# A graph attention layer and soft mixture of experts on one core: rows of dst numbers by DMA in place of TensorE's products

## The chip, the cores and the metric

The kernel runs on 1 core of one Trainium2 chip, as one launch. The metric is the device time in microseconds (us), less is better; the median of several runs is compared.

## The reference

x is 10000 x 768, float32; src and dst are 10000 node numbers each, sorted by dst. Two residual layers follow each other (the second, a soft mixture of 64 small networks, is far from the change):

```python
hh = layernorm(x).reshape(n, 12, 64)
ft = einsum('nhd,ed->nhe', hh, W_fc)
e  = leaky_relu(a1[src] + a2[dst])            # a1, a2: ft times attn_l, attn_r, per head
m  = segment_max(e, dst);  ee = exp(e - m[dst])
alpha = ee / segment_sum(ee, dst)[dst]
agg = segment_sum(alpha[:, :, None] * ft[src], dst)
x1 = x + relu(einsum('nhd,ed->nhe', hh, W_res) + agg)
out = x1 + soft_moe(layernorm(x1))
```

## The kernel before

Five instruction streams (SP, GpSimd, TensorE, ScalarE, VectorE) are written by hand and tied by semaphores; each engine works in the order of its program. The stages are: statistics and node rows of all 79 node tiles (to about 207 us), the **edge stage** (to about 412 us), a short stage that joins sums over tile borders, the node stage (to about 860 us), the experts' weights, and the final mix.

The edge stage walks over 80 tiles of 128 edges, in 20 groups of EG = 4. What a tile needs:

- GpSimd gathers the source nodes' rows (xg, 128 rows of 792 floats) by an indirect DMA, line 591, into a ring of 16 tiles, and reissues when VectorE is done with a slot (e_vv). The last 8 gathers of the table of dst values (tga) stand in the same queue behind group 3's.
- `same` (line 1392, VectorE, once a group): a 128 x 128 matrix a tile that is 1 where two edges have the same dst. It compares the tile's dst numbers down the partitions (dst_f) with the same numbers along a row, which must stand on every partition. That row comes from TensorE: dst_rows(n) multiplies a column of the identity, broadcast to 128 columns, with e_dstf (80 x 128, all dst numbers), four products into PSUM bank 7 (line 766), and counts e_row.
- VectorE also makes logits (sc, lk), running maxima by scans (pmax, smax, dif), one-hot tables for a histogram (hot_lo, hot_hi), and the scaled rows vv (line 1423, one a tile).
- TensorE: logits_out (line 774), weights_back (791, 792), histogram (780), weight_sums (800) once a group, and tile_sums (810, 811), `same` times vv, once a tile.
- ScalarE copies each tile's sums from PSUM to zo (a ring of 4), and waits first for the DMA that stored that slot before. SP stores zo to seg_rows (line 457), 396 KB each; a store is issued when ScalarE has counted e_z for its tile.

In iteration n (tiles t0 to t0 + 3) VectorE runs this order, so that the next group's preparation lies between this group's scaled rows:

```python
scaled_row(t0)
logits_of_group(n + 1); same_of_group(n + 1)
scaled_row(t0 + 1); maxima_of_group(n + 1)
scaled_row(t0 + 2); hot_of_group(n + 1)
scaled_row(t0 + 3); normalise_weights(n + 1)      # waits for weight_sums, line 800
```

TensorE's order in the same iteration is tile_sums(t0), logits_out(n+1), tile_sums(t0+1), dst_rows(n+2), weights_back(n+1), tile_sums(t0+2), histogram(n+1), weight_sums(n+1), tile_sums(t0+3). ScalarE's is rows_out(t0), exponentials(n+1), rows_out(t0+1), weights_and_maxima(n+1), rows_out(t0+2), sums_of_weights(n+1), rows_out(t0+3).

SP loads the first six tiles of x for the node stage (xn, line 447, 384 KB each) before its loop over the stores of the edge stage.

Of the kernel before, what the change touches and what calls it, by code (L numbers as in the profile page):

```python
# [23 lines left out]
I32 = mybir.dt.int32  # L24
# [3 lines left out]
P = 128  # L28
# [46 lines left out]
def build(nc, x, src, dst, w_cat, w_fc, attn, slots, scale, w1, b1, w2, b2, norm_w, out):  # L75
    N, D = x.shape
    H, DH = attn.shape[1] // 2, w_fc.shape[0]
    S, _, F = w1.shape
    FULL, TAIL = N // P, N % P
    NT = FULL + 1  # L80
    C = D // P
    ET = 80
    EG = 4
    GROUPS = ET // EG
# [24 lines left out]

    node_rows = nc.dram_tensor("node_rows", (N, WIDE), F32).ap()  # L110
    node_table = nc.dram_tensor("node_table", (N, TAB), F32).ap()
    seg_rows = nc.dram_tensor("seg_rows", (ET * P, ROW), F32).ap()
    x1_dram = nc.dram_tensor("x1_dram", (N, D), F32).ap()

    ctx = ExitStack()
    with ctx:
        def sb(name, shape, dt=F32):
            return ctx.enter_context(nc.sbuf_tensor(name, shape, dt))

        def sem(name):  # L120
            return ctx.enter_context(nc.semaphore(name))


        ident = sb("ident", [P, P])
# [30 lines left out]
        e_dstf = sb("e_dstf", [ET, P])  # L155
# [9 lines left out]
        def scratch(name, shape, dt=F32):  # L165
            return ph.enter_context(nc.sbuf_tensor(name, shape, dt))
# [12 lines left out]
        e_dst = scratch("e_dst", [ET, P], I32)  # L179
# [27 lines left out]

        ph = ExitStack()
        sc = scratch("sc", [P, EG, H])
        lk = scratch("lk", [P, EG, H])  # L210
        flagx = scratch("flagx", [P, ET, H])
        flagT = scratch("flagT", [EG * H, GROUPS, P + 1])
# [11 lines left out]
        same = scratch("same", [P, 2, EG, P])  # L224
# [76 lines left out]
        def bank(b, n=512, at=0):  # L301
            return ps[:, b * 512 + at:b * 512 + at + n]


        def sems(names):
            return [sem(n) for n in names.split()]

        s_in, s_edge_in, s_edge_pad, s_ident, s_pool, s_need, s_zero = sems("s_in s_edge_in s_edge_pad s_ident s_pool s_need s_zero")
# [5 lines left out]
            "a_bn a_mv a_ve a_rstd a_hh a_mr a_tr a_ev a_att a_row a_tab a_out")  # L314
        a_st = [sem(f"a_st_{i}") for i in range(NU)]

        e_tab = [sem(f"e_tab_{i}") for i in range(4)]
        e_x = [sem(f"e_x_{i}") for i in range(4)]
        e_out = [sem(f"e_out_{i}") for i in range(4)]
# [1 line left out]
        e_ft, e_flag_ev = sems("e_ft e_flag_ev")  # L321
        e_exp, e_back, e_em, e_hist, e_hot, e_init = sems(
            "e_exp e_back e_em e_hist e_hot e_init")
        e_vv, e_row, e_same, e_mm, e_z, e_lm, e_l, e_rl, e_al, go = sems("e_vv e_row e_same e_mm e_z e_lm e_l e_rl e_al go")
        b_in, b_ff, b_fix, b_dve, b_pe, b_act = sems("b_in b_ff b_fix b_dve b_pe b_act")

        n_x = [sem(f"n_x_{i}") for i in range(NU)]
# [42 lines left out]
        def w_slot(load):  # L370
            k = load % RING
            return wr[:, k, :] if k < RS else wr2[:, k - RS, :]
# [4 lines left out]
        def out_group(t):  # L377
            return t % XO // OG
# [29 lines left out]
        def _(sp):  # L408
# [16 lines left out]
            sp.dma_start(slots_sb[:, :], slots[:, :]).then_inc(s_in, 16)  # L425
            sp.dma_start(scale_sb[:, :], scale.rearrange("(s a) -> s a", a=1)).then_inc(s_in, 16)
            sp.dma_start(wn[:, :], norm_w.partition_broadcast(P)).then_inc(s_in, 16)


            def store_row(st):  # L430
# [15 lines left out]
            for t in range(NU):  # L446
                sp.dma_start(xn[:, t, :], x[t * P:(t + 1) * P, :]).then_inc(n_x[t], 16)

            ahead = (GROUPS - 1) * EG
            for t in range(ET):  # L450
                if t == ahead:
                    for j in range(4):
                        sp.wait_ge(e_out[j], 16 * (ahead // 4))
                    sp.dma_start(rr[0:ahead, :], seg_rows.rearrange("(k p) r -> k p r", p=P)[0:ahead, P - 1, :])\
                        .then_inc(b_in, 16)
                sp.wait_ge(e_z, t + 1)
                sp.dma_start(seg_rows[t * P:(t + 1) * P, :], zo[:, t % 4, :]).then_inc(e_out[t % 4], 16)
                if t >= ahead:
                    sp.dma_start(rr[t:t + 1, :], zo[P - 1:P, t % 4, :]).then_inc(b_in, 16)
# [67 lines left out]
            for i in range(XO // OG):  # L527
                last = max(t for t in range(NT) if out_group(t) == i)
# [178 lines left out]
        def _(pe):  # L707
            mm, tr = nc.tensor.matmul, nc.tensor.transpose
# [7 lines left out]
            for i, m in enumerate((e_srcf, e_dstf, e_flag)):  # L716
                last = tr(bank(7, ET, i * ET), m[:, :], ident[0:ET, 0:ET])
# [5 lines left out]
               start=True, stop=True).then_inc(s_pe, 1)  # L723
            pe.wait_ge(s_copies, 11)
            pe.wait_ge(s_dve, 16)
            for c in range(C):
                last = tr(bank(7, S, c * S), slots_sq[:, c * P:(c + 1) * P], ident[0:S, 0:S])
# [29 lines left out]

            pe.wait_ge(a_tab, NT)

            def dst_rows(n):  # L760

                if n >= 1:
                    pe.wait_ge(e_same, n)
                for j in range(EG):
                    t = n * EG + j
                    last = mm(bank(7, P, j * P), ident[0:ET, t:t + 1].broadcast_to([ET, P]), e_dstf[:, :],
                              start=True, stop=True)
                last.then_inc(e_row, 1)

            def logits_out(n):  # L770
                pe.wait_ge(e_lk, n + 1)
                if n >= 1:
                    pe.wait_ge(e_dif, n)
                tr(ps[0:EG * H, 4 * 512:4 * 512 + P], lk[:, :, :].rearrange("p k h -> p (k h)"), ident[:, :])\
                    .then_inc(e_tr, 1)
# [8 lines left out]
            def weights_back(n):  # L784

                pe.wait_ge(e_exp, n + 1)
                pe.wait_ge(e_sm, n + 1)
                if n >= 1:
                    pe.wait_ge(e_lm, 2 * n)
                    pe.wait_ge(e_rl, n)  # L790
                tr(bank(5, EG * H), eeT[:, :], ident[0:EG * H, 0:EG * H])
                tr(bank(5, EG * H, EG * H), smax[:, :], ident[0:EG * H, 0:EG * H]).then_inc(e_back, 1)
# [22 lines left out]
            for n in range(GROUPS):  # L815
                last = tr(ps[0:EG * H, n * P:(n + 1) * P],
                          flagx[:, n * EG:(n + 1) * EG, :].rearrange("p k h -> p (k h)"), ident[:, :])
            last.then_inc(e_ft, 1)
            dst_rows(0)
            pe.wait_ge(e_flag_ev, 1)  # L820
            logits_out(0)
            dst_rows(1)
            weights_back(0)
            histogram(0)
            weight_sums(0)
            for n in range(GROUPS):
                t0, more = n * EG, n + 1 < GROUPS
                tile_sums(t0)
                if more:
                    logits_out(n + 1)  # L830
                tile_sums(t0 + 1)
                if n + 2 < GROUPS:
                    dst_rows(n + 2)
                if more:
                    weights_back(n + 1)
                tile_sums(t0 + 2)
                if more:
                    histogram(n + 1)
                    weight_sums(n + 1)
                tile_sums(t0 + 3)  # L840
# [100 lines left out]
            for i in range(2):  # L941
                last = tr(ps[0:ET, W_AT + i * H:W_AT + (i + 1) * H], m_exp[:, i * ET:(i + 1) * ET], ident[0:H, 0:H])
# [21 lines left out]
            for c in range(C):  # L964
                last = tr(ps[0:S, c * P:(c + 1) * P], ysum[:, c:HD:C], ident[:, :])
# [3 lines left out]
            for n in range(QUADS):  # L969
                pe.wait_ge(*w_landed(n))  # L970
                pe.wait_ge(f_win, n + 1)
                for c in range(C):
                    for j in range(G):
                        last = mm(ps[j * GR:(j + 1) * GR, j * 512:j * 512 + F], yw[:, n % 2, j, c, :],  # L974
                                  w_slot(n)[:, j * C * F + c * F:j * C * F + (c + 1) * F],
                                  start=(n == 0 and c == 0), stop=(n == QUADS - 1 and c == C - 1))
# [6 lines left out]
            for n in range(QUADS):  # L983
                pe.wait_ge(*w_landed(QUADS + n))
                for at, width in ((0, 512), (512, D - 512)):
                    for b in range(G * F // 32):
                        j, q, r = b // 3, b // 4, b % 4
                        rows = slice(r * 32, (r + 1) * 32)
                        last = mm(ps[j * GR:(j + 1) * GR, 2 * r * 512 + at:2 * r * 512 + at + width],  # L989
                                  hz[rows, q, n * GR:(n + 1) * GR],  # L990
                                  w_slot(QUADS + n)[rows, q * D + at:q * D + at + width],
                                  start=(n == 0), stop=(n == QUADS - 1))
# [259 lines left out]
        def _(dve):  # L1252
            v = nc.vector
# [132 lines left out]

            def same_of_group(n):
                t0 = n * EG
                dve.wait_ge(e_row, n + 1)
                if n >= 2:  # L1390
                    dve.wait_ge(e_mm, (n - 1) * EG)
                v.tensor_tensor(same[:, n % 2, :, :], bank(7).rearrange("p (k e) -> p k e", k=EG),
                                dst_f[:, t0:t0 + EG].unsqueeze(2).broadcast_to([P, EG, P]), ALU.is_equal)\
                    .then_inc(e_same, 1)

# [230 lines left out]
            for b in range(G * F // 32):  # L1626
                j, m, q, r = b // 3, b % 3, b // 4, b % 4
                last = v.tensor_copy(
                    hz[r * 32:(r + 1) * 32, q, :].rearrange("p (n k) -> p n k", k=GR + 1)[:, :, 0:QUADS + 1:QUADS],
                    ps[m * 32:(m + 1) * 32, 4 * 512 + j * GR:4 * 512 + j * GR + QUADS].unsqueeze(2)  # L1630
                    .broadcast_to([32, QUADS, 2]))
            link(last)

            for j in range(G):
                rows, r = slice(j * GR, (j + 1) * GR), 3 - j
                last = v.tensor_copy(ps[rows, 2 * r * 512:2 * r * 512 + D], zeros[rows, 0, 0:1].broadcast_to([GR, D]))
# [52 lines left out]
```

## Time and profile before

| | |
|---|---|
| median of 3 runs | 1104.02 us (1100.56 to 1105.85) |
| profiled execution | 1102.62 us |
| its span, first to last instruction | 1100.8 us |
| TensorE, VectorE, ScalarE, GpSimd busy | 84%, 76%, 52%, 39% |

In the rows below an engine's name is PE (TensorE; PEld its weight loads), DVE (VectorE), ACT (ScalarE), POOL (GpSimd) or SP; L766 is line 766. Busy times are in us, the DMA share is the mean busy share of the core's 16 DMA engines, and the granted clock is a share of TensorE's full 2.4 GHz. "DMA to landing" runs from a transfer's issue to its completion.

### The profile page before, as it was taken

What the parts mean: (1) busy time and instruction counts of PE and PEld (TensorE: products, weight loads), DVE (VectorE), ACT (ScalarE), POOL (GpSimd) and SP (SyncE); (2) the same over time, 40 slices, a digit from 0 to 9 for tenths busy, and PEclk for the clock granted to TensorE, in tenths of its full rate; (3) what the DMA queues carried; (4) which work ended last, traced back from release to release, by engine and by line L of the source; (5) the groups of instructions that cost most, each with busy time, mean ns of one, the idle gap of its engine ahead of it and who ended that gap; (6) DMA issues with size and microseconds to landing.
All of it is one profiled execution on the core that took longest, in us unless ns stands there. A gap on an engine that the chain in (4) does not pass through costs nothing.

```text
span 1100.8 us, 24871 instructions
## 1 busy us (share of the span) xinstructions
PE 921.0 (84%) x7741; PEld 739.3 (67%) x7741; DVE 831.6 (76%) x1695; ACT 567.3 (52%) x1124; POOL 426.9 (39%) x594
## 2 busy tenths in 40 slices
PE   1999999677999993669999999999999667597777
PEld 0999999554556552668888888888888455354444
DVE  5888888366788872759999999999999585475545
ACT  1778888533455551346676667666676223022111
POOL 1155552388865401525554455544554240000000
PEclk9999999879999995879999999999999878899888
DMA  4899999778999945956665565555554499999999
GB/s 137 283 363 365 363 367 357 250 293 310 372 392 366 363 191 202 334 212 213 201 201 196 185 205 193 175 197 186 183 190 150 146 364 401 400 358 414 415 414 379
DMA packets 121776, 310.59 MB, mean 282 GB/s; under 512 B 25920, under 2 KB 27356, under 8 KB 121722
## 3 DMA queue, kind: packets, MB, share of 16 engines
q1 hardware_dynamic: 76762, 205.36, 50.1%
q0 software_dynamic: 15488, 51.24, 14.5%
q10 hardware_dynamic: 29472, 53.29, 13.6%
q8 instruction: 30, 0.49, 0.2%
q14 instruction: 24, 0.20, 0.0%
HBM read 197.55 MB, written 127.09 MB: 295 GB/s over the span
## 4 chain that ended last, share of the span: by engine, by line
DVE 28%; PE 11%; issue 10%; DMA 6%; ACTq 2%; DVEq 1%; ACT 1%; POOL 1%; POOLq 0%; SPq 0%
DVE gat L1551 7%; DVE x L1554 7%; PE ps L1006 4%; DMA out<-xo 3%; DVE bnn L1556 3%; PE ps L989 3%; DVE uu L1568 2%; DVE bnn L1557 2%; PE ps L974 2%; ACTq L1247 2%; DMA xo<-x_dram 2%; DVE mvn L1562 1%; DVE gmax L1518 1%; DMA xn<-x 1%; DVE pg L1534 1%
## 5 line engine op out<-in xcount | busy, mean ns | idle before, releaser
L897 PE MATMUL ps<-wres,hnT 128*128 128x128 f32 x948 | 122.5, 280 | 12.2 <-DVE gat L1551 11.3
L571 POOL DMA_INDIRECT tga<-node_table,dst_i x80 | 87.8, 1097 | 114.5 <-DMA node_table<-table 72.9
L591 POOL DMA_INDIRECT xg<-node_rows,src_i x80 | 105.5, 1318 | 57.5 <-DVE vv L1423 30.0
L897 PEld LDWEIGHTS ps<-wres,hnT 128*128 128x128 f32 x948 | 115.5, 197 | 12.8 <-issue 11.7
L740 PE MATMUL ps<-wfc,haT 128*128 128x132 f32 x948 | 121.5, 278 | 0.4 <-ACT table L1026 0.4
L1661 DVE TENSOR_TENSOR xo<-ps,xo 128x768 f32<-128x768 f32 x79 | 75.5, 957 | 57.8 <-PE ps L1006 50.7
L860 PE MATMUL ps<-slT,uT 128*128 128x64 f32 x948 | 116.0, 273 | 0.9 <-ACT uT L1026 0.9
L611 POOL DMA_INDIRECT agg<-seg_rows,ixn x80 | 87.4, 1093 | 71.6 <-POOL ixn L605 62.1
L740 PEld LDWEIGHTS ps<-wfc,haT 128*128 128x128 f32 x948 | 113.8, 192 | 0.9 <-issue 0.6
L860 PEld LDWEIGHTS ps<-slT,uT 128*128 128x128 f32 x948 | 113.3, 194 | 1.2 <-ACT uT L1026 1.1
L810 PE MATMUL ps<-vv,same 128*128 128x512 f32 x160 | 91.5, 654 | 13.6 <-DVE vv L1423 13.3
L1026 ACT ACTIVATE hnT<-ps 128x768 f32<-128x768 f32 x79 | 64.0, 810 | 74.0 <-PE ps L851 74.0
L1026 ACT ACTIVATE uT<-ps 128x768 f32<-128x768 f32 x79 | 63.6, 805 | 71.6 <-PE ps L903 71.6
L1026 ACT ACTIVATE exT<-ps 128x256 bf16<-128x256 f32 x79 | 29.1, 383 | 131.0 <-PE ps L1017 94.2
L1551 DVE SCALAR_TENSOR_TENSOR gat<-agg,has_edge,ps 128x768 f32<-128x768 f32 x79 | 79.6, 1008 | 14.8 <-DMA agg<-seg_rows,ixn 8.9
L1166 ACT ACTIVATE hn<-xn,table 128x768 f32<-128x768 f32 x80 | 81.4, 1018 | 13.1 <-DMA xn<-x 13.0
L1026 ACT ACTIVATE zo<-ps 128x768 f32<-128x768 f32 x80 | 64.6, 807 | 45.8 <-PE ps L811 44.6
L1568 DVE SCALAR_TENSOR_TENSOR uu<-x,mvn,wn 128x768 f32<-128x768 f32 x79 | 80.2, 1015 | 5.8 <-PE ps L887 0.3
L1006 PE MATMUL ps<-y_a,exT 128*128 128x512 bf16 (+1 forms) x158 | 57.3, 363 | 30.9 <-ACT exT L1026 23.4
L750 PE MATMUL ps<-ident,ha 128*128 128x128 f32 x474 | 69.8, 284 | 12.2 <-DVE ha L1336 11.6
L1554 DVE SCALAR_TENSOR_TENSOR x<-gat,xn 128x768 f32<-128x768 f32 x79 | 75.7, 958 | 2.7
L851 PE MATMUL ps<-ident,hn 128*128 128x128 f32 x474 | 68.1, 281 | 11.0 <-ACT uT L1026 10.7
(254 smaller groups left out, 1976.4 us busy)
## 6 DMA issues: line engine op xcount, KB each, us to landing
wr<-w SPq DMA_DIRECT2D x32, 1152.0 KB, 12.4
seg_rows<-zo SPq DMA_DIRECT2D x80, 396.0 KB, 5.6
node_rows<-frow SPq DMA_DIRECT2D x78, 396.0 KB
xn<-x SPq DMA_DIRECT2D x79, 384.0 KB, 3.4
xa<-x ACTq DMA_DIRECT2D x78, 384.0 KB, 4.8
x_dram<-x SPq DMA_DIRECT2D x78, 384.0 KB, 2.5
out<-xo SPq DMA_DIRECT2D x78, 384.0 KB, 11.6
xo<-x_dram ACTq DMA_DIRECT2D x54, 384.0 KB, 13.2
```

What stands on the lines that cost most here:

```text
L571: g.indirect_dma_start(out=tga[:, k, :], out_offset=None, in_=node_table[:, :], in_offset=bass.IndirectOffsetOnAxis(ap=dst_i[:, k:k + 1], ...
L591: g.indirect_dma_start(out=xg[:, t % XR, :], out_offset=None, in_=node_rows[:, :], in_offset=bass.IndirectOffsetOnAxis(ap=src_i[:, t:t + 1 ...
L611: g.indirect_dma_start(out=agg[:, r, :], out_offset=None, in_=seg_rows[:, :], in_offset=bass.IndirectOffsetOnAxis(ap=ixn[:, r, :], axis=0) ...
L740: last = mm(bank(4 + 2 * b + c // 3, FC, c % 3 * FC), haT[:, b, c * P:(c + 1) * P], wfc[:, c, :], start=True, stop=True)
L810: mm(bank(2 * b), same[:, n % 2, j, :], vv[:, j, 0:512], start=True, stop=True)
L860: last = mm(bank(LOGITS[par], S, k * S), uT[:, c * P:(c + 1) * P], slT[:, c, :], start=(c == 0), stop=(c == C - 1))
L897: last = mm(bank(3, P, c * P), hnT[:, c * P:(c + 1) * P], wres[:, :], start=True, stop=True)
L1006: last = mm(bank(2 * b, width, at), exT[:, b, e:e + P], y[:, at:at + width], start=(i == 0), stop=(i == len(parts) - 1))
L1026: return nc.scalar.activation(o, i, ACT.Copy)
L1551: v.scalar_tensor_tensor(gat[:, :], agg[:, r, 0:D], has_edge[:, bass.ds(st.t, 1)], bank(3, D), ALU.mult, ALU.add).then_inc(n_sum, 1)
L1554: v.scalar_tensor_tensor(x1[:, r, :], gat[:, :], 0.0, xn[:, st.slot, :], ALU.max, ALU.add).then_inc(n_x1, 1)
L1568: v.scalar_tensor_tensor(uu[:, st.slot, :], x1[:, r, :], mvn[:, par, k, 0:1], wn[:, :], ALU.subtract, ALU.mult).then_inc(n_u, 1)
```

## The change

The dst numbers, padded, are first stored from SBUF to a table in device memory (dst_padded, 80 x 128, int32). From it SP loads, for each group, the 512 numbers of four tiles onto all 128 partitions (256 KB), into one of two buffers. VectorE's `same` reads this buffer instead of PSUM bank 7; TensorE's products and their calls are gone. Rows 0 and 1 are loaded ahead of SP's loop over the stores and behind the six xn loads; row n + 2 is issued at the third tile of group n, ahead of that tile's store.

```diff
+    dst_padded = nc.dram_tensor("dst_padded", (ET, P), I32).ap()
...
+        dst_row = scratch("dst_row", [P, 2, EG * P], I32)
...
+            sp.wait_ge(s_edge_in, 64)
+            sp.dma_start(dst_padded[:, :], e_dst[:, :]).then_inc(s_dstp, 16)
...
+            def row_in(n):
+                if n >= 2:
+                    sp.wait_ge(e_same, n - 1)
+                sp.dma_start(dst_row[:, n % 2, :],
+                             dst_padded[n * EG:(n + 1) * EG, :]
+                             .rearrange("k p -> (k p)").partition_broadcast(P)).then_inc(e_row[n % 2], 16)
+
+            sp.wait_ge(s_dstp, 16)
+            row_in(0)
+            row_in(1)
             ahead = (GROUPS - 1) * EG
             for t in range(ET):
+                if t % EG == 2 and t // EG + 2 < GROUPS:
+                    row_in(t // EG + 2)
...
-            def dst_rows(n):
-
-                if n >= 1:
-                    pe.wait_ge(e_same, n)
-                for j in range(EG):
-                    t = n * EG + j
-                    last = mm(bank(7, P, j * P), ident[0:ET, t:t + 1].broadcast_to([ET, P]), e_dstf[:, :],
-                              start=True, stop=True)
-                last.then_inc(e_row, 1)
...
-            dst_rows(0)
             pe.wait_ge(e_flag_ev, 1)
             logits_out(0)
-            dst_rows(1)
...
-                if n + 2 < GROUPS:
-                    dst_rows(n + 2)
...
             def same_of_group(n):
                 t0 = n * EG
-                dve.wait_ge(e_row, n + 1)
+                dve.wait_ge(e_row[n % 2], 16 * (n // 2 + 1))
...
-                v.tensor_tensor(same[:, n % 2, :, :], bank(7).rearrange("p (k e) -> p k e", k=EG),
+                v.tensor_tensor(same[:, n % 2, :, :], dst_row[:, n % 2, :].rearrange("p (k e) -> p k e", k=EG),
                                 dst_f[:, t0:t0 + EG].unsqueeze(2).broadcast_to([P, EG, P]), ALU.is_equal)\
```

## Rows read from the trace of the kernel before

**Rows 1.** The page: the span, and its line of the engines' busy times.

```profile
span 1100.8 us, 24871 instructions
PE 921.0 (84%) x7741; PEld 739.3 (67%) x7741; DVE 831.6 (76%) x1695; ACT 567.3 (52%) x1124; POOL 426.9 (39%) x594
```

**Rows 2.** Busy us in stretches; last three columns: granted clock, DMA share, GB/s.

```profile
263.00:270.00 7.00, 5.42 (x17) 3.38 (x18) 5.55 (x11) 1.65 (x6) 6.07 (x4) 0.76 0.98 395
309.92:318.79 8.87, 8.31 (x40) 5.24 (x40) 7.19 (x15) 4.41 (x12) 4.72 (x4) 1.00 1.00 387
389.79:398.67 8.88, 8.32 (x40) 5.25 (x40) 7.21 (x16) 4.52 (x13) 0.00 (x0) 1.00 0.46 185
397.43:405.64 8.21, 7.49 (x32) 4.19 (x31) 7.19 (x14) 4.40 (x13) 0.00 (x0) 1.00 0.49 197
```

**Rows 3.** VectorE's timeline: start, length (us), what [idle before <- its end].

```profile
222.80 0.26 DVE L1369 TENSOR_TENSOR sc<-xg,tga 128x48 f32<-128x48 f32 x1 [6.88 <-DMA xg<-node_rows,src_i]
...
262.90 0.21 DVE L1369 TENSOR_TENSOR sc<-xg,tga 128x48 f32<-128x48 f32 x1 [4.76 <-DMA xg<-node_rows,src_i]
...
263.27 0.68 DVE L1392 TENSOR_TENSOR same<-ps,dst_f 128x512 f32<-128x512 f32 x1
...
273.71 0.68 DVE L1392 TENSOR_TENSOR same<-ps,dst_f 128x512 f32<-128x512 f32 x1
...
309.92 0.68 DVE L1392 TENSOR_TENSOR same<-ps,dst_f 128x512 f32<-128x512 f32 x1
...
380.92 0.68 DVE L1392 TENSOR_TENSOR same<-ps,dst_f 128x512 f32<-128x512 f32 x1
```

**Rows 4.** The same, in the last turns of the edge stage.

```profile
397.43 0.96 DVE L1423 TENSOR_TENSOR vv<-xg,al 128x768 f32<-128x768 f32 x1
...
398.67 0.68 DVE L1392 TENSOR_TENSOR same<-ps,dst_f 128x512 f32<-128x512 f32 x1
...
402.11 0.68 DVE L1382 TENSOR_TENSOR hot_lo<-lo_f,iota_f 128x512 bf16<-128x512 f32 x1
...
404.91 0.46 DVE L1414 RECIPROCAL rl<-ps 128x48 f32<-128x48 f32 x1 [0.85 <-PE ps L800]
...
405.64 1.82 DVE L1423 TENSOR_TENSOR vv<-xg,al 128x768 f32<-128x768 f32 x2
```

**Rows 5.** Waits (us, times, longest): DVE 300:380, POOL 309:380, ACT 290:320.

```profile
DVE rl L1414 <- PE ps L800: 13.7, 9, 1.6
...
POOL xg L591 <- DVE vv L1423: 29.7, 24, 1.9
...
ACT zo L1026 <- DMA seg_rows<-zo: 13.7, 10, 2.2
```

**Rows 6.** Timeline of TensorE, after the one long stall and in a steady turn.

```profile
263.41 0.29 PE L774 MATMUL ps<-ident,lk 128*48 128x128 f32 x1 [3.65 <-DVE lk L1376]
...
312.92 1.06 PE L766 MATMUL ps<-e_dstf,ident 80*128 80x128 f32 x8
```

**Rows 7.** Landing times of the stores seg_rows<-zo issued in 290:320, 320:350, 386:405.

```profile
DMA to landing us min/median/max: 6.6/7.6/9.4
...
DMA to landing us min/median/max: 4.7/5.6/6.7
...
DMA to landing us min/median/max: 2.3/2.3/4.6
```

**Rows 8.** Timeline of ScalarE: the copy of tile 73, iteration 18's second.

```profile
401.86 0.81 ACT L1026 ACTIVATE zo<-ps 128x768 f32<-128x768 f32 x1
```

**Rows 9.** Issue of a store (ns); landings of xn (node stage), wn, first xn.

```profile
L457 SPq DMA_DIRECT2D seg_rows<-zo x78: 319/320/557, 234.0 to 412.0; - x78
...
DMA to landing us min/median/max: 2.6/3.4/12.5
...
DMA to landing us min/median/max: 4.0/4.0/4.0
...
DMA to landing us min/median/max: 2.9/9.6/14.2
```

More of the change, by code:

```diff
@@ L315, in build @@
         a_st = [sem(f"a_st_{i}") for i in range(NU)]
+        e_row = [sem(f"e_row_{i}") for i in range(2)]
+        s_dstp = sem("s_dstp")
         e_tab = [sem(f"e_tab_{i}") for i in range(4)]
@@ L323, in build @@
             "e_exp e_back e_em e_hist e_hot e_init")
-        e_vv, e_row, e_same, e_mm, e_z, e_lm, e_l, e_rl, e_al, go = sems("e_vv e_row e_same e_mm e_z e_lm e_l e_rl e_al go")
+        e_vv, e_same, e_mm, e_z, e_lm, e_l, e_rl, e_al, go = sems("e_vv e_same e_mm e_z e_lm e_l e_rl e_al go")
         b_in, b_ff, b_fix, b_dve, b_pe, b_act = sems("b_in b_ff b_fix b_dve b_pe b_act")
```

## Prediction

> **What bounds the kernel now.** I read the page first for the shares of the whole span [rows 1], then found the edge stage by VectorE's `same` comparisons, the last at 398.67 us [rows 4], and asked for the busy times of single turns of its loop [rows 2]. TensorE is the fullest compute engine there (8.31 us of 8.87), and the DMA engines read 1.00 as long as both the gathers (xg, GpSimd's queue) and the stores (seg_rows, SP's queue) run. So two things could bound the stage, and the views have to part them.
>
> The starts of `same` do so. From 309.92 to 380.92 they are 8 turns of 8.87 us [rows 3], and so is the next. In the turn from 389.79 the gathers have ended and the DMA share is only 0.46, and it still takes 8.88 us [rows 2]. So what sets the turn is not the DMA engines but the loop of TensorE and VectorE: in 300 to 380 us VectorE waits for nothing but the sums of weights (L800), 9 times, 13.7 us [rows 5]. TensorE's order inside a turn says why: two tile sums, then the products with identity columns (L766, 8 passes, 1.06 us [rows 6]), then the transposes back, the third tile sum, histogram, weight sums, which leave 0.56 us of the turn idle [rows 2].
>
> The DMA engines have no time to spare, though. The stores that land in 2.3 us (median) when the gathers are over need 5.6 us while they run, and 7.6 us in 290 to 320 us [rows 7]. What one store costs in engine time: four of them make a share of 0.46 in 8.88 us, so 4.1 us a turn, 1.02 us each for 396 KB [rows 2].
>
> **Part 1: the products leave TensorE.** Of the 20 calls of dst_rows, 18 stand in the loop, and iteration 18 already has none (n + 2 is no longer below 20). It is the experiment in the trace: from vv at 397.43 to vv at 405.64 are 8.21 us, against 8.88 [rows 2, 4]; VectorE's wait for L800 is 0.85 us there [rows 4], 13.7/9 = 1.5 us before [rows 5]. Not the whole 1.06 us comes free, as the third tile sum then waits for VectorE. I take 0.66 us a turn, where nothing else binds.
>
> **Part 2: `same` reads SBUF and int32.** 0.68 us now, from PSUM; hot_lo of the same 128x512 from SBUF takes 0.68 us too [rows 4]. Cost nothing; the bound by its size is 0.1 us either way. It lies on VectorE's path of the loop.
>
> **Part 3: 256 KB more a turn on SP's queue.** At a store's rate a row of dst numbers on 128 partitions costs 256/396 of 1.02 us, 0.66 us of engine time. The turn holds 8.87 us of DMA work if the share is taken as work; if a gather costs only what a store costs, 8.2 us. With the row 8.9 to 9.5 us. So even a row that is never late leaves a full turn of 8.9 us or so, and the 0.66 us of part 1 can be cashed only where gathers no longer run.
>
> **Part 4: the wait that VectorE gets.** This decides. row_in(n) is issued in SP's program at t % 4 == 2, behind the store of the second tile of iteration n - 2, and same(n) is in iteration n - 1, ahead of that iteration's second scaled row. "Two groups ahead" is thus by the clock less than one turn. Followed in one turn: same starts 398.67, the second tile's copy zo starts 401.86 and ends 402.67 [rows 4, 8], 4.0 us later, and does so without a product on TensorE or a wait for a store. Then SP issues the store, 0.32 us [rows 9], then the row. A turn therefore can't be shorter than 4.0 + 0.4 + L, with L from the row's issue to its landing. For 8.21 us L may be 3.8, for 8.87 us it may be 4.5.
>
> What L is the trace doesn't show; bounds from near rows. From below: xn loads of 384 KB in the node stage, min 2.6, median 3.4 us [rows 9]; the broadcast of wn, 384 KB, 4.0 us [rows 9]. Our row is smaller, but its queue works in order and the 396 KB store entered just before it. With idle engines about 1.3 + (1.0 - 0.4) + 0.66 = 2.6 us, where 1.3 is the 2.3 us landing less its 1.0 us of data. From above: the store ahead lands 5.6 us after its issue at full share, the row follows 0.4 later and needs 256/396 of the 2.2 us that a store gets in a shared turn (8.87/4), so 5.6 - 0.4 + 1.4 = 6.6 us. That would be a turn of 11.0 us, but a longer turn unloads the engines. Between 5.6 us at share 1.00 and 2.3 at 0.46, landing falls 0.61 us for 0.1 of share, and the row's own part from 1.4 to 0.66. With 9.5 us of work a turn of 10.4 us is at 0.92 and gives landing 5.1, L 6.0, turn 10.4: it closes. With 8.9 us it closes at 10.1. I take 10.2 us, nearer to the upper row, since this stretch is the loaded one.
>
> What is late next: behind `same` on VectorE stand the scaled rows, so TensorE's second tile sum, ScalarE's copy, the next store and the next row; it is a closed ring, and the price recurs each turn.
>
> **How many turns.** Before 262.90 us differences are swallowed: VectorE waits there 4.76 us for gather data [rows 3], which GpSimd and the DMA engines set. The slow start goes into it: row 0 is queued behind six xn loads of 384 KB, which beside the first gathers land up to 14.2 us after their issue [rows 9]; with its own 0.66 us, doubled by the gathers, and 1.3 us of latency behind the last of them it holds `same` and the first logits, now at 222.80 us [rows 3], back by an estimated 2 to 3.5 us. So do the 0.66 us won in the first turns. If that cover were gone, the start would cost these 3 us. From 263.27 to 380.92 lie 13 turns, 117.65 us [rows 3, 4]. 13 of 10.2 us are 132.6, +15.0 us. Behind them two more turns still have products today (iterations 16 and 17) and little DMA load; each saves 0.66, -1.3 us. Sum +13.7 us.
>
> The rest costs nothing: the 40 KB store of dst numbers before the first stage goes in SP's slack ahead of the first node rows, SP gains some 0.35 us a group against 8.87, and GpSimd, which now waits 29.7 us for VectorE in 309 to 380 us [rows 5], has cover for gathers issued late.
>
> Against the profiled execution, 1102.62 us (span 1100.8 and 1.8 around it), this is 1116.3; the median of the runs is 1.4 above that execution, so 1118.
>
> **Rivals.**
> A, the row ring as above: 1118 us. For it: the stores' landing times; against: L is put together, not seen. Chance 0.60; its own range 1109 to 1132 (turns of 9.5 to 11.2 us).
>
> B, rows are in time: L stays under 4.5 us, turns fall to the DMA work, 8.9 us at best. 13 x (8.9 - 9.05) = -2, less 1.3: -3.3 us, 1101. If the engines in truth have slack (gathers that stretch to fill it), turns reach 8.21: 13 x 0.84 = 11, with the tail -12 us, 1092. It decides at L below 3.8. For it: wn's 4.0 us. Against: no store in 320 to 350 us landed in less than 4.7 us [rows 7]. The Trainium skill speaks for B: "DMA: Bandwidth & Descriptors", section "Anatomy of one DMA", puts a transfer at about 2.0 us plus its bytes at 436 GB/s, which I make 2.6 us for the row, by an estimate from that page, and the kernel would end at 1092. The trace agrees for stores when gathers are over (2.3 us against the page's 2.9) and not while they run (5.6). Chance 0.22: 0.10 for the 8.21 us turns, 0.12 for about 1101.
>
> C, TensorE's clock falls as well: it waits some 2 us more a turn for VectorE. After the one long stall (3.65 us before L774 [rows 6]) the stretch 263 to 270 us ran at a granted 0.76 of 2.4 GHz, so part of it at 1.2 GHz [rows 2], and that turn took 10.44 us instead of 8.87 [rows 3], 1.6 us. If every second turn pays this, +10 us on A: 1128, up to 1139 if each does. Against: gaps of 2 us aren't in a steady turn now, so there is no row. Chance 0.10.
>
> D, the row delays the stores behind it so far that ScalarE, not VectorE, is the end of the ring: in 290 to 320 us it already waited 13.7 us for stores [rows 5], at landings of 7.6 us, and turns were 9.0 us. With 1.4 us more on two of four stores, turns of 9.3 to 9.6: +4 to +7, less 1.3: 1106 to 1110. Chance 0.08.
>
> **Numbers.** The likeliest is A, 1118 us. The range keeps A, D, most of C and the upper half of B: 1100 to 1133. A measurement of this kernel tells 0.5% (5.5 us) from no change. Faster (under 1098.5): the 0.10 of B and a little, 0.12. Same: the rest of B, a low D or A, 0.19. Slower: 0.69.
>
> **What would show it.** The profile of the changed kernel should have VectorE waiting before `same` for the DMA dst_row in about 13 turns, 1.5 to 2.5 us each, none in the last two; turns of 10 to 10.5 us, then 8.2; a row's landing near 6 us in the loaded stretch and under 3.5 behind it; the DMA share under 1.00 there; same at 0.68 us; the wait for gathers near 262 us smaller. Wrong if the row lands in under 4.5 us under load, or the starts of `same` keep 8.9 us or less.

## The result, and the profile after

The kernel got slower: 1127.43 us (median of 4 runs, 1120.12 to 1136.34) against 1102.29 us of the kernel before, ratio 1.0258 with a 95% interval of 1.0221 to 1.0296 (the quotient of the two medians is 1.0228, inside it). The forecast was 1118 us, in a range of 1100 to 1133.

The page of the changed kernel, span and busy times (before: [rows 1]): 25.1 us more of span, with less work on TensorE.

```profile
span 1125.9 us, 24572 instructions
PE 905.7 (80%) x7581; PEld 716.7 (64%) x7581; DVE 833.0 (74%) x1695; ACT 566.6 (50%) x1124; POOL 413.3 (37%) x594
```

VectorE's waits between 265 and 410 us (us in total, times, longest; before: [rows 5]). A wait for the DMA of dst_row is there 14 times, 28.3 us, that did not exist; the wait for the weight sums is still there.

```profile
DVE same L1396 <- DMA dst_row<-dst_padded: 28.3, 14, 3.3
DVE rl L1418 <- PE ps L808: 19.3, 13, 2.2
```

VectorE's timeline at chosen turns (start, length, what, idle before and what ended it), to be held beside [rows 3, 4]: same(3) waits, the logits of group 4 (263.26) no longer wait for gathers, same(4) stands at 266.86 in place of 263.27 and same(17) at 408.06 in place of 380.92. Behind it, with the gathers over, the wait is down to 0.28 us, but not gone, and a turn takes 8.57 us.

```profile
226.89 0.69 DVE L1396 TENSOR_TENSOR same<-dst_row,dst_f 128x512 f32<-128x512 int32 x1 [16.45 <-DMA dst_row<-dst_padded]
...
255.41 0.69 DVE L1396 TENSOR_TENSOR same<-dst_row,dst_f 128x512 f32<-128x512 int32 x1 [2.27 <-DMA dst_row<-dst_padded]
...
263.26 0.20 DVE L1373 TENSOR_TENSOR sc<-xg,tga 128x48 f32<-128x48 f32 x1
...
266.86 0.69 DVE L1396 TENSOR_TENSOR same<-dst_row,dst_f 128x512 f32<-128x512 int32 x1 [3.16 <-DMA dst_row<-dst_padded]
...
377.96 0.69 DVE L1396 TENSOR_TENSOR same<-dst_row,dst_f 128x512 f32<-128x512 int32 x1 [1.94 <-DMA dst_row<-dst_padded]
...
388.02 0.69 DVE L1396 TENSOR_TENSOR same<-dst_row,dst_f 128x512 f32<-128x512 int32 x1 [1.77 <-DMA dst_row<-dst_padded]
...
408.06 0.69 DVE L1396 TENSOR_TENSOR same<-dst_row,dst_f 128x512 f32<-128x512 int32 x1 [1.66 <-DMA dst_row<-dst_padded]
...
416.63 0.69 DVE L1396 TENSOR_TENSOR same<-dst_row,dst_f 128x512 f32<-128x512 int32 x1 [0.28 <-DMA dst_row<-dst_padded]
```

The ring of one clean turn, from same at 377.96, on three engines. TensorE's second tile sum starts when VectorE's late scaled row is there:

```profile
379.57 1.12 PE L818 MATMUL ps<-vv,same 128*128 128x512 f32 x2 [2.19 <-DVE vv L1427]
```

ScalarE copies it out:

```profile
381.17 0.81 ACT L1030 ACTIVATE zo<-ps 128x768 f32<-128x768 f32 x1
```

SP issues the store and, behind it, the row:

```profile
382.00 0.32 SPq L475 DMA_DIRECT2D seg_rows<-zo  x1
382.37 0.43 SPq L458 DMA_DIRECT2D dst_row<-dst_padded  x1
```

The row is issued 4.41 us after same began; 5.65 us later same(n + 1) begins, at 388.02. Issue to landing of the rows in 300 to 400 us, min, median and max:

```profile
DMA to landing us min/median/max: 5.6/5.7/7.2
```

The two rows issued in 405 to 430 us, with the gathers over:

```profile
DMA to landing us min/median/max: 4.1/4.1/4.1
```

4.4 us to the issue and 4.1 us of landing are the 8.57 us of the turns there.

Busy times of four turns (length, engines, then granted clock, DMA share, GB/s; before: [rows 2]). The clean turn is 10.06 us at full clock. The turns of 12.99 and 10.78 us have the same work, but a granted 0.87 and 0.84.

```profile
266.86:277.64 10.78, 8.77 (x31) 4.83 (x31) 7.27 (x14) 3.60 (x11) 4.44 (x4) 0.84 1.00 353
287.76:300.75 12.99, 9.01 (x31) 4.86 (x31) 7.27 (x14) 4.69 (x13) 4.71 (x4) 0.87 0.98 361
377.96:388.02 10.06, 7.50 (x31) 4.19 (x31) 7.27 (x14) 4.24 (x13) 4.72 (x4) 1.00 1.01 347
416.63:425.18 8.55, 7.48 (x33) 4.18 (x32) 7.27 (x14) 4.41 (x12) 0.00 (x0) 1.00 0.60 222
```

In the long turn the first pair of passes behind TensorE's wait takes 2.04 us, against 1.12 us in the clean one, so most of it ran at the lower of the two levels, 1.2 GHz:

```profile
289.37 2.04 PE L818 MATMUL ps<-vv,same 128*128 128x512 f32 x2 [2.08 <-DVE vv L1427]
```

The waits ahead of the two pairs are nearly alike, 2.08 us here and 2.19 us in the clean turn. What the rows show is that the lowered clock comes behind such waits, not why in one turn and not in the next.

The long turn has a second loss. Its row is issued 5.75 us after same in place of 4.41, and lands after another 7.24 us in place of 5.65:

```profile
293.51 0.43 SPq L458 DMA_DIRECT2D dst_row<-dst_padded  x1
...
300.75 0.69 DVE L1396 TENSOR_TENSOR same<-dst_row,dst_f 128x512 f32<-128x512 int32 x1 [3.34 <-DMA dst_row<-dst_padded]
```

So the edge stage is 26.5 us longer up to the scan that follows it (435.64 against 409.12 us):

| part | us |
|---|---|
| same(4) later, 266.86 against 263.27 | +3.6 |
| 13 turns to same(17) at the clean 10.1 us, 131.3 against 117.65 | +13.7 |
| 6 of them with a granted 0.84 to 0.87, above 10.1 us each: 10.78, 12.99, 10.78, 12.93, 10.73, 12.09 us | +9.7 |
| the other turns' deviation from 10.1 | +0.2 |
| the rest to the scan, 27.58 against 28.20 | -0.6 |

The 9.7 us of the six turns have two parts: their rows are issued 5.0 to 5.75 us after same, 5.8 us in all above 4.41 each, and three of them (7.2, 7.2 and 6.7 us) land late, 3.9 us in all. The late issue is the slower TensorE's. The late landing is not tied to the clock: the turn from 255.41 us has a granted 1.00 and its row took 7.0 us. The parts are rounded; the other stages are 1.4 us shorter together (25.1 us of span).

### The profile page after: what moved, and what is told of

It reads as the page before. It is cut to its first block, busy times and chain, and to the rows that moved or that the text cites. A ratio compares the mean times of both kernels' runs of the same rounds, so it can differ in the third digit from the quotient of the medians.

```text
span 1125.9 us, 24572 instructions
## 1 busy us (share of the span) xinstructions
PE 905.7 (80%) x7581; PEld 716.7 (64%) x7581; DVE 833.0 (74%) x1695; ACT 566.6 (50%) x1124; POOL 413.3 (37%) x594
## 4 chain that ended last, share of the span: by engine, by line
DVE 26%; PE 12%; issue 10%; DMA 5%; ACTq 2%; SPq 2%; DVEq 1%; ACT 1%; POOL 0%; POOLq 0%
DVE gat L1555 6%; DVE x L1558 6%; PE ps L1010 4%; DVE bnn L1560 3%; DMA out<-xo 3%; PE ps L993 3%; DVE uu L1572 2%; DVE bnn L1561 2%; PE ps L978 2%; ACTq L1251 2%; DMA xo<-x_dram 2%; SPq L497 1%; DVE gmax L1522 1%; DVE mvn L1566 1%; DMA xn<-x 1%
## 5 line engine op out<-in xcount | busy, mean ns | idle before, releaser
L818 PE MATMUL ps<-vv,same 128*128 128x512 f32 x160 | 96.6, 688 | 47.1 <-DVE vv L1427 45.3
L609 POOL DMA_INDIRECT xg<-node_rows,src_i x80 | 94.0, 1175 | 98.7 <-DVE vv L1427 69.9
L589 POOL DMA_INDIRECT tga<-node_table,dst_i x80 | 83.0, 1038 | 115.9 <-DMA node_table<-table 69.8
L1030 ACT ACTIVATE haT<-ps 128x768 f32<-128x768 f32 x79 | 63.9, 808 | 26.5 <-PE ps L768 26.1
```

What stands on the lines that cost most here:

```text
L589: g.indirect_dma_start(out=tga[:, k, :], out_offset=None, in_=node_table[:, :], in_offset=bass.IndirectOffsetOnAxis(ap=dst_i[:, k:k + 1], ...
L609: g.indirect_dma_start(out=xg[:, t % XR, :], out_offset=None, in_=node_rows[:, :], in_offset=bass.IndirectOffsetOnAxis(ap=src_i[:, t:t + 1 ...
L818: mm(bank(2 * b), same[:, n % 2, j, :], vv[:, j, 0:512], start=True, stop=True)
L1030: return nc.scalar.activation(o, i, ACT.Copy)
```

## The experiments

The theory was the ring: a row's issue hangs on the same turn's comparison, so a turn is 4.4 us plus the landing. The rival was that the 256 KB a group are too much for loaded DMA engines, wherever the row is waited for. Ratios are against the kernel before in the same batch, with 95% intervals.

**Rows a turn earlier.** Row n + 3 at the third tile of group n; the same bytes, buffers and queue. A free buffer is there: same(n) is over a turn before.

```diff
+            row_in(2)
...
-                if t % EG == 2 and t // EG + 2 < GROUPS:
-                    row_in(t // EG + 2)
+                if t % EG == 2 and t // EG + 3 < GROUPS:
+                    row_in(t // EG + 3)
```

> The changed kernel, with each row issued one turn earlier (row n+3 at the third tile of group n, row 2 ahead of the loop); same bytes, same two buffers, same queue. Theory T1 (the turn is the ring same, second scaled row, tile sum, copy, store, row landing): the row now has a whole turn more, VectorE no longer waits for dst_row after the start, turns of about 8.2 to 8.9 us, TensorE's clock stays full, 1100 us or somewhat less (1092 to 1102). Rival T2 (256 KB more a group is what the loaded DMA engines can't carry): VectorE waits elsewhere, for gathers or ScalarE for stores, turns stay at 10 us or more, 1120 to 1128 us.

1101.85 us, ratio 1.0015 (0.9989 to 1.0041). After the first wait (16.2 us) VectorE never waits for a row, though the rows now take 9.2 us to land (median in 265 to 400 us). Two turns of it: some have the full gain, others don't, at the same DMA share and with the clock at 1.00.

```profile
298.64:310.19 11.55, 7.38 (x31) 4.26 (x32) 7.27 (x16) 5.11 (x15) 5.85 (x5) 1.00 1.02 399
318.63:326.85 8.22, 7.32 (x32) 4.04 (x31) 7.20 (x16) 3.69 (x11) 4.76 (x4) 1.00 1.02 401
```

ScalarE waits for its stores now (260 to 380 us; 18.5 us in 14 waits in the kernel before), and TensorE's tile sums wait for ScalarE to empty their PSUM bank:

```profile
ACT zo L1031 <- DMA seg_rows<-zo: 59.9, 40, 4.2
...
PE ps L819 <- ACT zo L1031: 16.0, 15, 2.7
```

13 turns take 119.17 us, 9.2 on average, where 8.2 to 8.9 were expected. So the whole loss of the change, 25 us, goes with the issue time; but the bytes eat the gain.

**One row for all groups.** Row 0 alone is loaded, and every group is compared with it; the other groups' dst numbers are left out, so the sums are not the reference's.

```diff
-                dve.wait_ge(e_row[n % 2], 16 * (n // 2 + 1))
+                dve.wait_ge(e_row[0], 16)
...
-  same[:, n % 2, :, :], dst_row[:, n % 2, :] ... ALU.is_equal
+  same[:, n % 2, :, :], dst_row[:, 0, :] ... ALU.is_le
```

> The changed kernel with one row loaded once and read by every group (the comparison is with the first group's dst numbers, and less-or-equal in place of equal, so the segment sums are not the reference's); no row traffic in the turns, no wait for rows, no products on TensorE. Both theories: turns of 8.2 us everywhere after the wait for gathers, 13 x 0.84 + 1.3 = 12 us under the kernel before, near 1090 us. If T2's opposite were true, that TensorE's products never mattered while gathers run, turns would stay at 8.9 us and the time at 1101.

1087.11 us, ratio 0.9864 (0.9835 to 0.9892). From 264 us on turns are 8.22 us but for one of 9.34:

```profile
317.96:326.18 8.22, 7.50 (x32) 4.20 (x32) 7.20 (x15) 4.42 (x12) 7.00 (x5) 1.00 1.02 398
```

That is the 0.66 us of part 1 in full, with all gathers and stores running. ScalarE waits for stores here too, but in short waits that reach TensorE only once, for 0.6 us (260 to 380 us, against 16.0 us above):

```profile
ACT zo L1027 <- DMA seg_rows<-zo: 39.9, 43, 2.3
```

The difference to the run before, 15 us, is the price of the row traffic when it is hidden. GpSimd has hardly any slack left here: its issues fill 7.00 us of the 8.22, with 0.30 us between them.

**The kernel before with the loads beside it.** TensorE's products and the PSUM comparison are back; the 20 loads go to the same buffers at the same places, unread (SP also waits there for the row two groups back to have landed).

> The kernel before (products on TensorE, comparison reads PSUM), with the changed kernel's store of dst numbers and its 20 row loads at their places, which nobody reads. T1: the bytes cost little, turns keep 8.9 to 9.2 us, 1102 to 1107 us; ScalarE waits a little more for stores. T2: the bytes are the cost, 13 turns of 10 us or more, 1115 us or more.

1105.48 us, ratio 1.0039 (1.0019 to 1.0059). The turn keeps its 8.87 us:

```profile
336.95:345.82 8.87, 8.31 (x40) 5.24 (x40) 7.19 (x15) 4.79 (x13) 4.73 (x4) 1.00 1.03 409
```

The rival falls as the cause of the 25 us: in turns of 8.87 us the bytes cost 4 us in the whole kernel. They cost more where turns would be 8.2 us.

**TensorE kept busy in its wait.** Products nobody reads stand ahead of the second tile sum; in the second run eight a group, from iteration 3 on.

```diff
                     logits_out(n + 1)
+                    fill()                       # 4 products into bank 7; second run: twice, if n >= 3
                 tile_sums(t0 + 1)
```

> The changed kernel plus four products a group with identity columns that nobody reads, on TensorE ahead of the second tile sum, so in the gap where it waits for VectorE's late row. If a third of the loss is the clock (turns of 12.9 us at a granted 0.87 beside turns of 10.1 at full clock), it stays at full rate, all 13 turns come to 10.1 us and the time falls by about 8 us against the changed kernel, to 1118 or so. If the long turns have another cause, such as a slower landing, nothing changes or it gets up to 2 us longer.

1124.72 us, ratio 1.022 (1.0165 to 1.0276), only 3 us under the changed kernel: two turns behind 300 us still had a granted 0.85 and 0.83, and the early turns got longer. That leaves it open, so the filling was doubled and kept out of the early turns:

> The changed kernel plus eight products a group that nobody reads (2.1 us at full clock) ahead of the second tile sum, from iteration 3 on only, so that the early turns are as in the changed kernel. With four products in every iteration the turns 4 to 17 took 143.0 us against 149.8, but two of them still ran at a granted 0.85, and the early turns got 5.6 us longer. If lowered clock is the other part of the loss, all turns from 4 on run at full clock and near 10.1 us, and the time is 6 to 9 us under the changed kernel (1127.4): 1118 to 1121. If the long turns come from elsewhere, it is at 1125 or more.

1120.83 us, ratio 1.0189 (1.0151 to 1.0227), as expected. All turns from same(4) on have a granted 1.00 and are 10.1 us on average:

```profile
300.53:310.70 10.17, 8.88 (x46) 5.65 (x46) 7.27 (x14) 4.18 (x12) 4.72 (x4) 1.00 0.97 338
320.83:330.93 10.10, 9.25 (x49) 6.03 (x48) 7.27 (x15) 4.38 (x13) 4.72 (x4) 1.00 0.98 343
360.88:370.94 10.06, 9.09 (x48) 5.86 (x47) 7.27 (x14) 4.21 (x13) 4.72 (x4) 1.00 1.01 358
```

same(4) to same(17) are 131.7 us against 141.2 in the changed kernel, with more work on TensorE, and the row is issued 4.4 to 4.5 us after same in every turn. The mean granted clock of its four executions is 0.940 to 0.949, against 0.927 to 0.939 in the changed kernel. So the filled wait kept the clock. (same(4) came 2.5 us later here, so the kernel wins 6.6.) The 9.5 us are not the clock's alone: no row took over 6.4 us to land here. And a run below without filling also has 132.4 us for these turns, four of them at a lowered clock; each kernel's turns are those of one execution.

**Where and how the row is issued.** One store earlier (t % 4 == 1):

> The changed kernel with each row issued one store earlier (at t % 4 == 1, behind the store of the group's first tile), about 2 us sooner in the turn. Ring theory: the turn is the way to the issue plus the landing of 5.7 us, so the wait before same falls by those 2 us, from 1.8 in a clean turn to 0 or a few tenths, turns 8.5 to 9.2, no turn with a lowered clock; 1103 to 1110 us. If the row's landing simply stretches until its queue has drained (the queue order is the cost, not the issue time), the wait shrinks by less than 1 us and the time stays over 1115.

1105.70 us, ratio 1.0055 (1.0032 to 1.0079). The issue now hangs on the first tile, which VectorE scales before same; the ring is open, and late turns go to 8.21 us or wait 1.3. The rows were issued 2 to 4 us sooner in the turn but took longer, 6.7 us (5.9 to 7.9), and one turn still had a granted 0.68:

```profile
388.22 0.69 DVE L1396 TENSOR_TENSOR same<-dst_row,dst_f 128x512 f32<-128x512 int32 x1 [1.31 <-DMA dst_row<-dst_padded]
...
396.43 0.69 DVE L1396 TENSOR_TENSOR same<-dst_row,dst_f 128x512 f32<-128x512 int32 x1
```

On ScalarE's queue, behind its copy of the second tile (shortened):

```diff
+   act.wait_ge(e_same, n + 1); act.wait_ge(e_z, t0 + 2)          # behind rows_out(t0 + 1)
+   act.dma_start(dst_row[:, n % 2, :], ... partition_broadcast(P)).then_inc(e_row[n % 2], 16)
```

> The changed kernel with rows 2 to 19 issued from ScalarE's queue, behind its copy of the second tile, so at the same moment of the turn, but not behind the stores in SP's queue. If the landing of 5.7 us is for the most part the place behind a store, it falls to 3 to 4 us, the waits of 1.8 us nearly vanish, and the time is 1102 to 1112 us. If it is the load on the 16 DMA engines whatever the queue, landing stays at 5 us or more and the time at 1118 or more.

1119.49 us, ratio 1.0179 (1.0134 to 1.0224). The issues, and the landing in 265 to 400 us:

```profile
L1157 ACTq DMA_DIRECT2D dst_row<-dst_padded x18: 332/333/360, 242.4 to 416.3; - x18
...
DMA to landing us min/median/max: 4.7/5.7/6.5
```

Without a store ahead of it in its queue the row lands in 5.7 us, as before. The place in the queue is not what makes L. The run is 8 us under the changed kernel all the same, and its 13 turns are 8.8 us shorter. Some 4 of them are the issue: with no store to issue first, the row leaves 4.10 us after same in place of 4.41. The rest is that no row in 265 to 400 us took over 6.5 us, and that four turns, not six, had a lowered clock; why is open.

Half the bytes (int16), at the late place:

> The changed kernel, rows at their late place, as int16: 128 KB a row in place of 256. In the ring the landing falls by the data part of the missing half, 0.33 us on idle engines and 0.7 us on loaded ones: waits of 1.1 to 1.5 in place of 1.8, clean turns 9.4 to 9.8 us in place of 10.1, fewer with a lowered clock, 1113 to 1121 us. If the landing is a matter of the bytes (5.7 us for 256 KB), it falls to 3 us, the wait is gone and the time is under 1105.

1119.54 us, ratio 1.017 (1.0122 to 1.0218). Landing in 265 to 400 us:

```profile
DMA to landing us min/median/max: 5.0/5.3/7.3
```

0.4 us less than for 256 KB. With the gathers over it is 4.1 to 4.2 us for 128 KB and 4.1 us for 256 KB. So neither half of the bytes nor the gathers' load makes most of L: 4.1 of the 5.7 us are there with the gathers over too. Nor is L fixed: the unread rows of the run above took 8.7 us and the early ones 9.2 us (medians in 265 to 400 us), in shorter turns. What the 4.1 us are made of no run here takes apart.

**The start.** Rows early, rows 0 and 1 also ahead of the xn loads.

> The kernel with rows a turn earlier, and rows 0 and 1 issued ahead of the six loads of x for the node stage. The first wait (16.2 us before the first same, first logits at 227 us in place of 222.8) goes: same 0 starts at 215 to 218 us, and the first logits at 223 to 224. If the start costs what it shows, the time falls by up to 4 us, to 1097 or so; if GpSimd's gathers for group 4, then issued later again because VectorE is busy earlier, take the gain back as a wait near 260 us, nothing changes (1101).

1099.36 us, ratio 1.0009 (0.9983 to 1.0035). VectorE's first comparison, first logits, and logits of group 4:

```profile
212.12 0.69 DVE L1398 TENSOR_TENSOR same<-dst_row,dst_f 128x512 f32<-128x512 int32 x1 [3.25 <-DMA dst_row<-dst_padded]
...
220.91 0.21 DVE L1375 TENSOR_TENSOR sc<-xg,tga 128x48 f32<-128x48 f32 x1 [8.10 <-DMA xg<-node_rows,src_i]
...
260.81 0.21 DVE L1375 TENSOR_TENSOR sc<-xg,tga 128x48 f32<-128x48 f32 x1 [6.28 <-DMA xg<-node_rows,src_i]
```

The first logits are 6 us earlier than with rows early alone (226.98 us), and the wait for gathers is back, 6.28 us. Nothing is won.

**Versions that beat the kernel before**, by 0.5% and 0.6%. Early, first and int16:

> As the run with rows early and first, with the dst numbers as int16, so 128 KB a row in place of 256. If what holds the turns at 9.5 to 11.5 us here and there with early rows is the load on the DMA engines (ScalarE waited 68 us for stores there, 42 with no rows), half of the row's load gives back about half of the 14 us between that run (1102) and the one without rows (1087): 1092 to 1096 us. If the count of packets counts and not their bytes, it is no better than with int32.

1094.83 us, ratio 0.9950 (0.9927 to 0.9973). Half the bytes give back 4 to 5 of the 15 us.

The first 13 rows, as int16, ahead of the first stage:

> The first 13 rows, int16, are loaded before the first stage's stores into 13 buffers, rows 13 to 19 a turn earlier than in the changed kernel into the buffers that have come free. The early turns carry no row traffic. With no row traffic at all the kernel ran in 1087, with int16 rows early 1095; the load of 1.6 MB before the statistics stage costs at most 4 us if its loads of x wait for it. If load in the turns is what is left, 1086 to 1092 us; if the gather wait near 260 us and the stores behind it set the rest, 1094 as before.

```diff
+    AHEAD = 13
+            sp.wait_ge(s_dstp, 16)               # before the first stage's stores
+            for n in range(AHEAD):
+                row_in(n)
...
+                if t % EG == 2 and AHEAD <= t // EG + 3 < GROUPS:
+                    row_in(t // EG + 3)
```

1093.18 us, ratio 0.9938 (0.9916 to 0.9961), the fastest that leaves nothing out, though just above the 1092 expected. Turns 6 to 14 take 8.2 us:

```profile
322.95:331.17 8.22, 7.50 (x32) 4.19 (x32) 7.19 (x15) 3.92 (x11) 7.00 (x5) 1.00 1.02 399
```

What keeps it from 1087 lies on both sides of that stretch: logits of group 4 wait 5.3 us for gathers again, at a granted 0.70 behind it, and the turn from 355.87 us takes 10.82 us, with one wait of 3.8 us for a store.

## Why the prediction was right, and where it was short

The measured 1127 us lies in the range, 9 us above the likeliest value. By the table, the ring's turns cost 13.7 us for the forecast 15.0, the start 3.6 for 0, the last turns gave 0.6 for 1.3; the 9.7 us of the six long turns were not in the sum at all.

**Part 1 and 2** were right: 0.66 us a turn (one row for all: 8.22), same at 0.69 us from int32 in SBUF.

**Part 3**, a turn of 8.9 to 9.5 us with a hidden row: early rows gave 9.2. But only the mean came out: single turns were 8.22 to 11.55 us, and the reason given was rough. The kernel before with the loads beside it kept 8.87 us, where 8.87 us of DMA work and a row's 0.66 would be 9.5. The share reads 1.00 in turns of 8.87 and of 10.06 us with more than one rate behind it, 372 GB/s (before, 263.27 to 380.92 us) and 347 GB/s, and 398 GB/s were moved at 8.22 us, so it is no measure of work left.

**Part 4** carried the forecast, and the ring was there: 4.4 us to the issue as worked out, L 5.65 to 5.7 us for 6.0, a clean turn of 10.1 us for 10.2. How L came about was wrong, so that 6.0 came near 5.7 is in part luck: it was built from a store ahead in the queue and the row's bytes, and the runs with the other queue (5.7 us) and half the bytes (5.3 us) show that neither makes most of it. The nearest row for it was wn's broadcast, 4.0 us [rows 9]: with the gathers over the rows took 4.1 us, where under 3.5 was forecast. So the last two turns still waited for a row, 0.28 and 0.26 us, where no wait was forecast.

**How many turns** failed in its first sentence, "before 262.90 us differences are swallowed". It took GpSimd's gathers as fixed. The start held the first logits back by 4.7 us (227.50 us against 222.80), for the 2 to 3.5 forecast, and the gathers came sooner. GpSimd issues them one behind the other, and some issues are long, while VectorE runs comparisons and scaled rows without a gap; in the changed kernel VectorE stood still longer at the start, and fewer were long. Before, on GpSimd's timeline, three issues of 3.6 to 3.8 us up to the fourth gather of group 4:

```profile
234.30 3.78 POOL L571 DMA_INDIRECT tga<-node_table,dst_i  x1 [0.30 <-issue]
...
243.34 3.55 POOL L571 DMA_INDIRECT tga<-node_table,dst_i  x1 [0.30 <-issue]
...
252.22 3.55 POOL L591 DMA_INDIRECT xg<-node_rows,src_i  x1 [0.30 <-issue]
256.07 0.94 POOL L591 DMA_INDIRECT xg<-node_rows,src_i  x1 [0.30 <-issue]
```

and in the changed kernel, one of 2.8 and one of 3.5 us:

```profile
234.31 1.25 POOL L589 DMA_INDIRECT tga<-node_table,dst_i  x1 [0.31 <-issue]
...
239.93 2.78 POOL L589 DMA_INDIRECT tga<-node_table,dst_i  x1 [0.30 <-issue]
...
247.53 3.53 POOL L609 DMA_INDIRECT xg<-node_rows,src_i  x1 [0.31 <-issue]
251.36 0.95 POOL L609 DMA_INDIRECT xg<-node_rows,src_i  x1 [0.30 <-issue]
```

The fourth gather is issued 4.7 us earlier, so the cushion was gone when rows 3 and 4 were 2.27 and 3.16 us late: +3.6 us for 0. With the start near its old place (220.91 us) the cushion was back (6.28 us), and it swallowed the 6 us.

**Rivals.** The step that cost most was to hold C apart from A, at a chance of 0.10. The lowered clock came behind the waits that A makes, and with products in them it stayed full, so C comes with A. Its price came out, +10 us "if every second turn pays": 6 of 13 did, 9.7 us. But in part by luck: the late issue that the clock makes is 5.8 us of it, 1.0 a turn and not 1.6; the other 3.9 are late landings, which C did not have. "Gaps of 2 us aren't in a steady turn now, so there is no row" was an argument for a wider likeliest case, not against C. A and C together are 1128 us. B fell (every row was late under load). So did the estimate of 2.6 us by the Trainium skill's "DMA: Bandwidth & Descriptors", section "Anatomy of one DMA": the lowest landing of a row in the changed kernel was 4.1 us, with the gathers over, and the stores' 2.3 us against 2.9 was a loose agreement. That section gives its fit for transfers that GpSimd issues; stores and rows are issued by SP. D did not show: in the changed kernel ScalarE hardly waits for stores; it does when rows are early (59.9 us), and then D's chain is there: ScalarE's waits reach TensorE (16.0 us).

## What to carry to other kernels

Judge a prefetch by the event that its issue waits for, not by how many groups ahead its index is: if this event hangs on the consumer of the prefetch, the landing time is in the loop once a turn. Issuing a turn earlier cost nothing and won back the whole loss. And a new wait on a feeding engine can lower the matrix engine's clock too, here in 6 of 13 turns: when the wait recurs, price that in the likeliest case.

## What the runs showed of the hardware

- With products that nobody reads in TensorE's wait, all 13 turns had a granted clock of 1.00, where six had 0.84 to 0.87 without them; together they took 131.7 us in place of 141.2. A lowered turn issued its row 0.6 to 1.3 us later.
- The DMA engines read a busy share of 1.00 to 1.03 at 347, 372 and 399 GB/s in the same stage. A share of 1.00 didn't tell that they were the bound.
- A broadcast row of 256 KB took 5.7 us from issue to landing under load, 128 KB took 5.3 us, and another queue left it at 5.7. With the gathers over it took 4.1 us, and 128 KB 4.1 to 4.2; issued a turn early, beside shorter turns, 9.2 us.
- GpSimd's issue of an indirect DMA took 0.94 us, and 3.5 us where VectorE's scaled rows and comparisons (hot_lo, hot_hi) ran on without a gap. The Trainium skill's "GPSIMD Engine Reference", section "Specifications", says that GpSimd shares its SBUF interfaces with VectorE, with contention when VectorE's instructions have two SBUF inputs; the rows of 3.5 us above fit that, and no run here took it apart.
